# Column-group sums of the attention's LayerNorm statistics, their path through VectorE, and the order of the first projection

### What does this kernel compute?

```
x = x + attn(layernorm(x), norm_weight, w_qkv, temperature, w_out)   # RMS norm inside attn
x = x + ffn(layernorm(x), W_Q, W_K, W_O, W_inv, V, W, U, b, router...)
# x: (8, 4096, 1024) float32
# layernorm(x): (x - mean) / sqrt(var + 1e-5), over the 1024 features
# attn: xn = x * rsqrt(mean(x*x) + 1e-6) * norm_weight ; q, k, v = w_qkv xn (3 x 128)
#       q, k scaled to norm 1 over the 4096 tokens; sim = q k^T (16x16 for each head)
#       out = softmax(sim) v ; out = w_out out
```

### Which lines change?

The matmuls of the statistics use 32 stationary columns instead of 64, and the even and odd chunks of x and of its square go to four groups of columns (PSUM partitions 0, 32, 64, 96). VectorE transposes that bank in 32x32 blocks (`a_turn`), picks one column of each block against a mask, and one float32 matmul with a stacked identity (`quadS`) adds the two halves and puts the sums by token, 128 x 16 for each of the two statistics (`a_sums`). Mean square, variance, Ln and Exp then work on 16 columns, and a transpose of a broadcast view makes the row of 512 (`a_row`). ScalarE squares all of x; VectorE's part of the squares is gone. `quadS` holds ones instead of 1/1024, and the feed-forward's mean scales by 1/1024 as it leaves PSUM. `quadS` is loaded behind tile 0 of x.

`proj0` stands four fold groups later, from hF's group 10 on, and its last two chunks go between groups of M. The load of its x is issued ahead of four small loads, and the load of M's weights ahead of the cast of R1T's last quarter.

```diff
-            for c in range(4 * h, 4 * h + 4):
-                if c == 5 and t >= SQ_ALL:
-                    e.wait_ge(S["a_sqv"], t - SQ_ALL + 1)
-                e.matmul(bank[b][0:64, :], negid[:, 0:64], rch(x16[t % 3], c), start=(c == 0),
-                         stop=(c == NCH - 1), tile_position=(0, 0))
-                i = e.matmul(bank[b][64:128, :], invd[:, 0:64], rch(xsq, c), start=(c == 0),
-                             stop=(c == NCH - 1), tile_position=(0, 64))
+            for c in range(4 * h, 4 * h + 4, 2):
+                for q, (ones, src) in enumerate(((negid, x16[t % 3]), (invd, xsq))):
+                    for k in range(2):
+                        r = 32 * (2 * q + k)
+                        i = e.matmul(bank[b][r:r + 32, :], ones[:, 0:32], rch(src, c + k), start=(c == 0),
+                                     stop=(c == NCH - 2), tile_position=(0, r))
             i.then_inc(S["a_msq"], 1)
+
+        def a_sums(t):
+            e.wait_ge(S["a_red"], t + 1)
+            e.matmul(bank[t % 2][:, 0:32], quadS, red, start=True, stop=True).then_inc(S["a_tok"], 1)
...
+        e.wait_ge(S["ld_quad"], 16)
         for oc in range(3):
             a_qkv(0, oc, 1)
+            if oc == 0:
+                a_sums(0)
...
                 for oc in range(2):
                     a_qkv(t, oc, 0)
                     a_qkv(t, oc, 1)
+                    if oc == 0:
+                        a_sums(t)
             a_transpose(t - 1)
             a_qkv(t, 2, 0)
             a_qkv(t, 2, 1)
+            if t == 1:
+                a_sums(1)
...
-        fold_wide("hF", 2, 6, WQb, R1Tb)
+        fold_wide("hF", 2, 8, WQb, R1Tb)
+        cast("R1T", 3)
+        fold_wide("hF", 8, 10, WQb, R1Tb)
...
-            if oc == 2:
-                cast("R1T", 3)
-            fold_wide("hF", 6 + oc, 7 + oc, WQb, R1Tb)
-        fold_wide("hF", 14, 16, WQb, R1Tb)
-        e.wait_ge(S["ld_WINT"], 16)
-        fold_wide("M", 0, 16, WINTb, WQb)
+            if oc == 6:
+                e.wait_ge(S["ld_WINT"], 16)
+            if oc < 6:
+                fold_wide("hF", 10 + oc, 11 + oc, WQb, R1Tb)
+            else:
+                fold_wide("M", oc - 6, oc - 5, WINTb, WQb)
+        fold_wide("M", 2, 16, WINTb, WQb)
...
+        def a_turn(t):
+            e.wait_ge(S["a_msq"], 2 * t + 2)
+            if t >= 1:
+                e.wait_ge(S["a_red"], t)
+                e.wait_ge(S["a_tok"], t)
+            e.transpose(m2b, bank[t % 2]).then_inc(S["a_turn"], 1)
+            e.wait_ge(S["consts"], 1)
+            e.wait_ge(S["a_turn"], t + 1)
+            col = m2b.rearrange("p (b c) -> p b c", c=32)[:, :, 0]
+            e.tensor_mul(red.rearrange("p (k b) -> p k b", k=2), col.unsqueeze(1).broadcast_to([128, 2, 16]),
+                         pickS.rearrange("p (k b) -> p k b", k=2)).then_inc(S["a_red"], 1)
+
         def a_var(t):
-            e.wait_ge(S["a_msq"], 2 * t + 2)
-            e.wait_ge(S["a_m2"], t + 1)
+            e.wait_ge(S["a_tok"], t + 1)
+            e.tensor_copy(tokS, bank[t % 2][:, 0:32]).then_inc(S["a_m2"], 1)
+            e.wait_ge(S["a_m2"], 2 * t + 1)
+            e.tensor_mul(m2t, tokS[:, 0:16], tokS[:, 0:16]).then_inc(S["a_m2"], 1)
+            e.wait_ge(S["a_m2"], 2 * t + 2)
             if t >= 1:
                 e.wait_ge(S["a_ln"], t)
-            e.tensor_sub(varb[64:128, :], bank[t % 2][64:128, :], m2b[64:128, :]).then_inc(S["a_var"], 1)
+            e.tensor_sub(vart, tokS[:, 16:32], m2t).then_inc(S["a_var"], 1)
+
+        def a_row(t):
+            e.wait_ge(S["a_rst"], t + 1)
+            if t >= 2:
+                e.wait_ge(S["a_ev"], 3 * (t - 1))
+            e.transpose(ssb[t % 2].rearrange("p (b c) -> p b c", c=32), over_partitions(rst)).then_inc(S["a_s"], 1)
...
         def a_scale(t):
             e.wait_ge(S["a_var"], t + 1)
-            e.activation(m2b[64:128, :], varb[64:128, :], AF.Ln, bias=epsA[64:128, :],
-                         scale=1.0 + EPS_RMS).then_inc(S["a_ln"], 1)
+            if t >= 1:
+                e.wait_ge(S["a_s"], t)
+            e.activation(rst, vart, AF.Ln, bias=epsA, scale=1.0 + EPS_RMS).then_inc(S["a_ln"], 1)
             e.wait_ge(S["a_ln"], t + 1)
-            if t >= 2:
-                e.wait_ge(S["a_ev"], 3 * (t - 1))
-            for rows in (slice(64, 128), slice(0, 64)):
-                e.activation(ssb[t % 2][rows, :], m2b[64:128, :], AF.Exp, scale=-0.5).then_inc(S["a_s"], 1)
+            e.activation(rst, rst, AF.Exp, scale=-0.5).then_inc(S["a_rst"], 1)
...
-        a_mean_square(0)
-        a_scale(0)
-        a_sq(1, 0)
-        a_sq(1, 1)
-        for t in range(1, NT):
-            if t == 1:
-                a_sq(2, 0)
-            a_mean_square(t)
-            if 2 <= t < NT - 1:
+        for t in range(NT):
+            if t + 1 < NT:
                 a_sq(t + 1, 0)
+            a_scale(t)
             if t + 1 < NT:
                 a_sq(t + 1, 1)
-            a_scale(t)
-            a_norm(t - 1, 0)
-            a_norm(t - 1, 1)
+            if t >= 1:
+                a_norm(t - 1, 0)
+                a_norm(t - 1, 1)
...
-        for t in range(3):
-            x_load(t)
-        for t in range(3, NT):
+        x_load(0)
+        small((quadS, "quad", "ld_quad"))
+        for t in range(1, NT):
             x_load(t)
...
-        small((r1bS, "r1b", "ld_r1b"), (r2bS, "r2b", "ld_r2b"), (ebS, "eb", "ld_eb"), (nvinvS, "nvinv", "ld_nvinv"))
-        small((quadS, "quad", "ld_quad"))
...
         load(0)
+        small((r1bS, "r1b", "ld_r1b"), (r2bS, "r2b", "ld_r2b"), (ebS, "eb", "ld_eb"), (nvinvS, "nvinv", "ld_nvinv"))
...
-        for q in range(2, 4):
-            weight_cast(R1Tb, "R1T", q)
+        weight_cast(R1Tb, "R1T", 2)
+        e.wait_ge(S["t_bO"], 1)
+        load(WINTb, "WINT", "ld_WINT")
+        weight_cast(R1Tb, "R1T", 3)
```

More of the change, by code:

```diff
@@ L87, in _host_prep @@
     nv = 1.0 / (TILE * np.arange(NT)[None, None, :, None] + token[:, :, None, :] + 1.0)
-    w["quad"] = np.tile(np.eye(32, dtype=np.float32) / D, (4, 4))
+    w["quad"] = np.tile(np.eye(32, dtype=np.float32), (4, 4))
     w["nvinv"] = np.repeat(nv.reshape(128, NT * 4, 1), 2, axis=2).reshape(128, -1).astype(np.float32)
@@ L136 @@
 VSLOT = _vorder()
-SQ_ALL = 3
 END_BANKS = (0, 1, 2, 7)
@@ L222, in build_program @@
     tokS = sb("tokS", [128, 32], F32)
+    pickS = sb("pickS", [128, 32], F32)
     m2t = sb("m2t", [128, 16], F32)
@@ L287, in build_program @@
         "ld_WK", "ld_Wf", "st_in0", "st_in1", "st_in2", "st_in3", "st_in4", "st_in5", "st_cast", "y_in0", "y_in1", "y_in2", "out_st",
-        "consts", "wq_gv", "wq_ga", "wq_mean", "wq_c", "a_msq", "a_sq", "a_sqv", "a_m2", "a_var", "a_ln", "a_s",
+        "consts", "wq_gv", "wq_ga", "wq_mean", "wq_c", "a_msq", "a_sq", "a_turn", "a_red", "a_tok", "a_m2", "a_var", "a_ln", "a_rst", "a_s",
         "a_qkv", "a_ev", "a_tr", "a_trs", "a_gram", "a_nsq",
@@ L475, in tensor_program @@
         fold_wide("hI", 0, 2, Mb, R1Tb)
-        e.wait_ge(S["ld_quad"], 16)
         token_sums(0)
@@ L612, in vector_program @@
             i = e.memset(ap_, val)
+        for k, val in enumerate((1.0, 0.0)):
+            e.memset(pickS[0:64, 16 * k:16 * k + 16], val)
+            i = e.memset(pickS[64:128, 16 * k:16 * k + 16], 1.0 - val)
         i.then_inc(S["consts"], 1)
[L614 to L619, removed]
         e.wait_ge(S["ld_gamma"], 16)
@@ L632, in vector_program, with over_partitions @@
                                    ALU.subtract).then_inc(S["wq_c"], 1)
-        def a_var(t):
-            e.wait_ge(S["a_msq"], 2 * t + 2)
-            e.wait_ge(S["a_m2"], t + 1)
+        def over_partitions(ap_):
+            return ap_.unsqueeze(2).broadcast_to([128, 16, 32])
+        def a_turn(t):
[9 more added lines that the diff above has]
+                         pickS.rearrange("p (k b) -> p k b", k=2)).then_inc(S["a_red"], 1)
+        def a_var(t):
+            e.wait_ge(S["a_tok"], t + 1)
[3 more added lines that the diff above has]
+            e.wait_ge(S["a_m2"], 2 * t + 2)
             if t >= 1:
                 e.wait_ge(S["a_ln"], t)
-            e.tensor_sub(varb[64:128, :], bank[t % 2][64:128, :], m2b[64:128, :]).then_inc(S["a_var"], 1)
+            e.tensor_sub(vart, tokS[:, 16:32], m2t).then_inc(S["a_var"], 1)
[4 more added lines that the diff above has]
+            e.transpose(ssb[t % 2].rearrange("p (b c) -> p b c", c=32), over_partitions(rst)).then_inc(S["a_s"], 1)
         def a_qkv(t):
-            e.wait_ge(S["a_s"], 2 * (t + 1))
+            e.wait_ge(S["a_s"], t + 1)
             for oc in range(3):
@@ L656, in a_trs @@
             e.tensor_copy(trs[t % 2], bank16[6]).then_inc(S["a_trs"], 1)
+        a_turn(0)
         a_var(0)
+        a_row(0)
         a_qkv(0)
+        a_turn(1)
         a_trs(0)
         a_var(1)
+        a_row(1)
         a_qkv(1)
         for t in range(2, NT):
-            if t + 1 < NT:
-                a_sq_tail(t + 1)
+            a_turn(t)
             a_var(t)
+            a_row(t)
```

(16 more changed lines are left out.)

### Where does the old version spend its time?

One profiled execution on the slowest core, in us unless ns is written; L12 is line 12 of the kernel. 1 busy time (PEld: TensorE's weight loads), 2 busy tenths in 40 slices (PEclk: granted clock), 3 DMA queues, 4 the chain that ended last, 5 costly groups with the idle time before them and its releaser, 6 DMA issues.

```text
span 854.4 us, 13206 instructions; the slowest of 8 cores (851.2 to 854.4 us)
## 1 busy us (share of the span) xinstructions
PE 836.2 (98%) x4541; PEld 380.7 (45%) x4541; DVE 463.7 (54%) x675; ACT 243.3 (28%) x384; POOL 288.6 (34%) x231
## 2 busy tenths in 40 slices
PE   4999999999999999999999999999999999999998
PEld 1444444444444444444444444444444444444443
DVE  3365323162112676567648667774765666572175
ACT  3897212312113413220420412232041222202200
POOL 2565644017001382180444408035341612710000
PEclk9999999999999999999999999999999999999999
DMA  8998998076222020142024014213301501120122
GB/s 265 337 347 309 326 259 138 0 136 112 49 100 99 1 58 1 50 148 58 13 96 147 2 50 157 49 51 112 93 2 65 174 17 50 50 57 31 69 58 99
DMA packets 25024, 90.44 MB, mean 106 GB/s; under 512 B 4096, under 2 KB 13952, under 8 KB 18944
## 3 DMA queue, kind: packets, MB, share of 16 engines
q1 hardware_dynamic: 23376, 78.63, 28.0%
q0 software_dynamic: 1584, 10.98, 7.6%
HBM read 83.54 MB, written 17.04 MB: 118 GB/s over the span
## 4 chain that ended last, share of the span: by engine, by line
PE 85%; DMA 13%; POOL 1%; SPq 1%; issue 0%; DVE 0%; POOLq 0%; DVEq 0%
PE pb L502 26%; PE pb L526 26%; PE pb L388 16%; PE pb L548 11%; DMA AvFI<-xT 5%; DMA ybuf<-xT 3%; DMA AvFI<-R1T 2%; DMA AvFI<-WOT 2%; PE pb L534 2%; PE pb L518 1%; PE pb L512 1%; POOL x L1150 1%; PE pb L556 1%; SPq L1079 0%; POOL R1Tb L1150 0%
## 5 line engine op out<-in xcount | busy, mean ns | idle before, releaser
L1032 ACT ACTIVATE hsb<-pb,r1bS 128x512 bf16<-128x512 f32 x128 | 88.0, 687 | 369.8 <-PE pb L502 369.2
L1201 POOL TENSOR_TENSOR yn<-ybuf,accM 128x512 bf16<-128x512 f32 x64 | 78.8, 1270 | 140.9 <-DVE accM L708 140.9
L526 PE MATMUL pb<-yn,AvFI 128*128 128x512 bf16 x512 | 121.0, 379 | 0.0
L526 PE MATMUL pb<-yn,R1Tb 128*128 128x512 bf16 x512 | 120.9, 379 | 0.0
L502 PE MATMUL pb<-yn,AhF 128*128 128x512 bf16 x512 | 117.5, 379 | 0.0
L502 PE MATMUL pb<-yn,AhI 128*128 128x512 bf16 x512 | 113.6, 379 | 0.0
L797 DVE TENSOR_TENSOR_SCAN cumS<-onesCol,carry,pb 128x512 f32<-128x512 f32 x56 | 71.5, 1277 | 56.8 <-PE pb L526 56.8
L548 PE MATMUL pb<-P,UO 128*128 128x512 bf16 x448 | 99.0, 379 | 0.0
L502 PEld LDWEIGHTS pb<-yn,AhF 128*128 128x128 bf16 x512 | 50.1, 98 | 60.4
L526 PEld LDWEIGHTS pb<-yn,R1Tb 128*128 128x128 bf16 x512 | 50.1, 98 | 60.4
L526 PEld LDWEIGHTS pb<-yn,AvFI 128*128 128x128 bf16 x512 | 49.4, 98 | 59.4
(11 more groups left out here) (170 smaller groups left out, 854.9 us busy)
## 6 DMA issues: line engine op xcount, KB each, us to landing
ybuf<-xT SPq DMA_DIRECT2D x8, 2048.0 KB, 8.6
outT<-ybuf SPq DMA_DIRECT2D x28, 512.0 KB, 2.7
P<-wts_by_expert SPq DMA_DIRECT2D x16, 512.0 KB, 6.6
AvFI<-xT SPq DMA_DIRECT2D x6, 1024.0 KB, 16.9
AhF<-xT SPq DMA_DIRECT2D x6, 1024.0 KB, 17.0
AhI<-xT SPq DMA_DIRECT2D x4, 1024.0 KB, 18.6
AvFI<-R1T SPq DMA_DIRECT2D x4, 1024.0 KB, 19.3
AhI<-U SPq DMA_DIRECT2D x2, 1024.0 KB, 16.8
```

Of the source, the lines that this page charges most:

```text
L526: i = e.matmul(bank[k], w[:, c * KR + (kc % 4) * 128:c * KR + (kc % 4 + 1) * 128], rch(yn[s % 2], c), start=(c == 0), stop=(c == NCH - 1))
L1032: e.activation(hsb[n % 8], bank[n % 2], AF.Gelu, bias=r1bS[:, k % 8:k % 8 + 1]).then_inc(S["gelu"], 1)
L1201: e.tensor_sub(rch(out, c), rch(y, c), accM).then_inc(S["cen"], 1)
```

### How fast was the old version?

| | before |
|---|---|
| time, median of 3 | 854.79 us |
| the profiled execution: time | 855.98 us |
| the profiled execution: span, slowest core | 854.4 us |
| granted TensorE clock, all cores | 1.000 |
| TensorE busy | 836.2 us (98%) |
| VectorE busy | 463.7 us (54%) |
| ScalarE busy | 243.3 us (28%) |
| GpSimd busy | 288.6 us (34%) |
| DMA, mean over the span | 106 GB/s |

### Faster or slower?

The edit cost 1.2% of the run time.

The changed kernel takes 865.78 us (median of 5 runs, 864.34 to 866.91) against 855.68 us before in the same comparison: a ratio of 1.0117, 95% interval 1.0094 to 1.0139. It is 10.1 us slower. A second comparison, later, gave 866.10 us and 1.0112 (1.0092 to 1.0132).

The account below looks back on a forecast made before the run. TensorE was taken to bound the kernel where the change acts. From 854.8 us, 3.9 us net for the statistics and 1.9 us for the first projection's wait were taken off, giving 849.0 us, range 845.0 to 853.0 us.

Parts of the forecast that it names:

- Four column groups halve the matmuls: Statistics matmuls of each tile on TensorE: four groups side by side take half of 1.85 us, about 0.86 us less.
- The small float32 matmul: New TensorE matmul in each tile's statistics: costs 0.14 us each, 0.8 us over six tiles.
- The shorter VectorE chain at 32 elements replaces passes of 0.6 to 0.7 us; the row of rstd no later than now: VectorE's chain after the statistics: shorter operations replace those passes, so the row of rstd was expected no later than before.
- Tiles 0 to 2 keep little: First tiles' statistics: little of the 0.86 us per tile is kept; tile 2's 0.46 us wait for squares stays.
- the forecast's 3.9 us: Net gain in the statistics: 4.7 us from 5.5 tiles at 0.86 us, less 0.8 us for new small matmuls.
- The 1.9 us wait at the first projection goes: TensorE's wait behind the x load: projection at about the old time, load issued about 3.5 us sooner, 1.9 us gained.
- The way to the other side: ScalarE's squares slip 1.5 us behind its scaling in six tiles: about 858 us; slower by over 1% had chance 0.05.

### Why the prediction missed

**The main cause of the measured outcome.** The kernel became 10.1 us slower (865.8 us against 855.7 us) because three new VectorE operations of 16 or 32 elements, each with both inputs in SBUF, are held until the GpSimd cast beside them ends. They are `red`, the product that picks the sums, `m2t`, the square of the mean, and `vart`, the variance, and average 1.28, 0.69 and 0.57 us, up to 1.9 us, where they take about 0.2 us undisturbed; they stand in the chain from the sums to the factor's row, and TensorE, VectorE's evacuations and the next squares wait behind them. Shown by a run that changed where one input of each comes from (PSUM instead of SBUF, with one copy of the mask to PSUM at the start) and nothing else: 0.21, 0.18 and 0.17 us each, and the kernel took 855.8 us, 10 us less.

**The forecast** was 849.0 us, 845.0 to 853.0, faster by 5.8 us than the 854.8 us it set out from; the change made the kernel slower.

**Four column groups halve the matmuls: right.** A tile's statistics went from 1.85 to 0.97 us, 0.88 us against the forecast 0.86. The small float32 matmul costs 0.14 us (49.90 to 50.04 us in the run with inputs from PSUM), as forecast. Where nothing waits, TensorE's cycle per tile fell from 7.80 to 7.07 us, 0.73 us against 0.72 by the forecast's numbers.

**"The shorter VectorE chain at 32 elements replaces passes of 0.6 to 0.7 us; the row of rstd no later than now": this step failed.** It priced the operations by size. In the changed kernel the chain is later and pulls the cycle with it: tile 3's statistics start at 47.15 us and tile 7's at 80.87, 8.4 us a tile instead of 7.8. There is a feedback: a late TensorE frees the x buffers late, so two casts run back to back, released by its projection (at 46.66, 55.18 and 63.65 us), just when the next `red` is due. The trace of before already had the sign of it. VectorE's share of the squares, both inputs in SBUF, took 0.94 us with no cast beside it and 2.28 us with one (timelines of VectorE and GpSimd, kernel before):

```profile
38.58 0.94 DVE L619 TENSOR_TENSOR xsq<-x 128x1536 bf16<-128x1536 bf16 x1
39.53 1.89 POOL L1150 CAST x<-AhF 128x2048 bf16<-128x2048 f32 x1 [1.64 <-PE pb L327]
...
45.09 1.89 POOL L1150 CAST x<-AhI 128x2048 bf16<-128x2048 f32 x1 [0.90 <-DMA AhI<-xT]
45.51 2.28 DVE L619 TENSOR_TENSOR xsq<-x 128x1536 bf16<-128x1536 bf16 x1
```

The cast ended at 46.98 us, and 46.98 + 0.81 is the square's end. There it cost TensorE nothing: none of its waits in that trace is for this square.

**"Tiles 0 to 2 keep little": too mild.** The wait of 0.46 us at tile 2 became 3.79 us, with 1.7 us of lost clock behind it. It is not the main cause: moving ScalarE's square ahead alone left the time at 865.75 us, as the wait moved to `red` (4.54 us). Once the VectorE operations were free, the same move brought the folds forward from 81.5 to 80.9 us on average over the eight cores. Waits of 2.0 us, for tile 2's squares, and 1.8 us, for the sums behind them, remain there. With the 0.5 us of before taken off they are about what this repaired kernel lacks: its folds start at 81 us, where the forecast's 3.9 us would have set 78. No run took them away.

**"The 1.9 us wait at the first projection goes": wrong in its reason and its size.** It went in the changed kernel only because TensorE came 10 us late. With the later projection and the earlier loads alone, the slowest core waited 1.99 us still. The projection's x was issued 1.3 us sooner on average over the cores, not 3.5 us, and landed 29.7 to 33.0 us after its issue instead of 20.9 to 26.2, because M's weights were loaded ahead of the last weight cast. With M's load put back behind that cast, in the otherwise repaired kernel, x landed after 23.0 to 24.1 us and no core waited. That kernel took 853.8 us against 856.7 us for the kernel before in the same comparison (ratio 0.9969, 0.9958 to 0.998). Whether putting the load back gave time by itself is not shown, as the repaired kernel with M's load ahead, 855.7 us, ran in another comparison with a ratio of 0.9962. The step also took from the sum what one core of eight had lost; the other seven did not wait there in that execution, and the next-slowest core's span, 853.4 us against 854.4, left 1.0 us to be won.

**The way to the other side** that the prediction named, squares slipping behind a longer chain to about 858 us, had the right shape and the wrong cause. The chain did hold the stage, at 865.8 us, by VectorE's blocked operations.

### What carries over to other kernels?

A small operation is priced by its operands' places before its size: if both inputs of a VectorE operation are in SBUF and GpSimd reads SBUF in long passes at that time, allow for the whole rest of that pass, and put one input in PSUM, as the matmul's result already is, when it stands in a chain. Look in the trace for one instruction with two durations, and set its ends against the other engines' ends. And before a wait is taken off the sum, ask on how many cores it stands, and whether the loads moved with it delay its own.

### What did the runs show of the hardware that was not expected?

- A VectorE product or difference of 16 or 32 elements a partition, with both inputs in SBUF, took 0.17 to 0.21 us or up to 1.88 us, by how much of a running GpSimd cast was left when it started. In the changed kernel the held ones end 0.02 to 0.05 us behind the cast. The casts of x kept their 1.89 us beside them. The hold also goes the other way: on core 0 of the kernel before, a cast that began at 45.19 us, beside a VectorE square that ran undisturbed from 44.83 to 45.78 us, took 2.35 us.
- TensorE's granted clock fell behind a wait of 2.02 us at the first projection in the kernel with the inputs from PSUM and ScalarE's square moved ahead, and did not behind one of 1.86 us at the same projection in the kernel before. From 134 to 136 us of the former (clock in the third column from the right) it was:

```profile
134.00:136.00 2.00, 2.00 (x6) 0.81 (x7) 1.63 (x3) 0.00 (x0) 1.27 (x2) 0.54 0.90 127
136.00:138.00 2.00, 2.00 (x7) 0.74 (x6) 0.00 (x0) 0.14 (x1) 1.25 (x1) 0.61 0.90 172
```

  That is 0.92 + 0.78 = 1.7 us more, so a wait of 2 us cost 3.7. The length of the wait alone does not decide: in the same execution a wait of 1.99 us that ended at 35.37 us, and one of 1.76 us behind it, left the clock at 1.00 from 34 to 44 us. What decides was not tried.
- A 2 MB load on SyncE's queue landed 22.5 to 26.5 us after its issue where the load of M's weights on GpSimd's queue was issued 18.7 us or more behind it (32 cores, four traces of three kernels), and 29.5 to 33.4 us where it was issued 16.0 to 18.3 us behind it (24 cores, three kernels). In the kernel before, which issues five small loads ahead of this one, it landed after 20.9 to 26.2 us at a distance of 16.0 to 17.2 us.
